# Expert phase of a two-layer vision transformer: weights, table of tiles and first gathers moved into phase one, biases added on TensorE

## The chip, the cores and the metric

The program runs on one core of one Trainium2 chip. The metric is the device time of one execution in microseconds (us), and of several runs the median. The engines are named PE or TensorE (matmul), DVE or VectorE, ACT or ScalarE, POOL or GpSimd, and SP or SyncE, which here only issues DMAs.

## The reference

64 images of 3x96x96 become 36 tokens each of 256 features (2304 tokens in all). Layer 0 has an attention of 16 heads with re-mixed heads and a feed-forward of 8 decision trees; layer 1 has an attention of 16 heads and a mixture of experts. All is float32. The change lies around the mixture of experts:

```python
logits = xf @ gate_w + gate_b                    # 16 experts, 2304 tokens
top_vals, top_idx = top_k(softmax(logits), 2)
h = einsum('td,edh->teh', xf, w1) + b1           # 256 -> 352 per expert
g = einsum('td,edh->teh', xf, w3) + b3
y = einsum('teh,ehd,te->td', silu(h) * g, w2, cw) + cw @ b2
z = silu(xf @ sw1 + sb1) * (xf @ sw3 + sb3) @ sw2 + sb2   # shared expert
return y + z
```

Only the two chosen experts of each token have a weight in `cw`, so the kernel computes just these.

## The kernel before, in words

**Phase one** runs over 8 blocks (r = 0 to 7) of 8 images, 288 tokens each. Per block it makes the embedding, the attention of layer 0, the trees, the attention of layer 1, the shared expert and the routing. Each engine has a written order, `PE_ORDER`, `ACT_ORDER`, `DVE_ORDER`, `POOL_ORDER` and `SP_ORDER`. Each name in it is a step; `>` after a name means that the step runs for the next block, `<` for the one before, `<<` for two before. `rounds` goes through the order once per round, so in a round past the last block only steps with `<` are left. The tail of the last block is what `<<` steps of block 7 do: `sh0` to `sh5` and `up0` to `up5` (shared expert), `lg` and `lh` (gate, top two), `rk` (rank of each token within its expert; `ranks` adds to `load`, the running count by expert), `shP0`, `shP1`, `shT` and `shN` (last sum, written to `out`).

The engines meet by semaphores. The scatters of `rk` on GpSimd write, for each token and choice, the token's number and gate weight into the DRAM table `slots`; each expert has a region of it. The normed tokens are stored in DRAM as `token_x` by SP's step `sh0`.

The SBUF tensor `we` holds the 16 experts' weights (17.4 MB in all). Most of phase one's own tensors are carved out of the same space: experts 0 to 10 (`EARLY`) lie under the first layer's attention tensors, 11 to 13 (up to `MIDDLE`) under the trees' weights, 14 and 15 under layer 1's projection and the gate. SP reads the first two pieces after its last round (L457, L461) and the third at the start of phase two (L1360). All 17.4 MB therefore come after the last `out` write.

**Between the phases** all engines meet: the block of phase one ends and that of phase two begins.

**Phase two** first makes a table of tiles on VectorE from `load`: counts rounded up to 128 rows per expert, the offsets of the experts by a small matmul, then for each of 51 tiles its expert and its first row in `slots`, worked out on one partition (`tilei`). Then it goes over 51 tiles of 128 slots. For tile t:

- SP loads 128 slots and the two biases of the tile's expert, spread over 128 partitions (352 KB), at most six tiles ahead; from the seventh tile on it waits for the scatter of six tiles before (L1368, L1370).
- GpSimd gathers the tile's token rows by an indirect DMA (L1383), three tiles ahead, and scatters the result with accumulation onto `out` (L1392). Each scatter waits for the one before, since both may touch the same row.
- TensorE transposes the rows (L1431), multiplies with w1 and w3 (`up`, L1436), transposes the activation (L1446) and multiplies with w2 (`down`, L1456). b2 is a row of w2, with a column of ones.
- ScalarE copies transposes out of PSUM (L1488, L1494), computes tanh (L1501) and scales the result by the gate weight (L1513).
- VectorE adds the bias to each product out of PSUM (`hb` L1558, `gb` L1563), and forms silu (L1560) and the product (L1566).

Setup before block 0 is a chain of VectorE steps, among them clears of the eight PSUM banks (L965); it goes on when the small inputs, loaded on ScalarE's queue, are there (L970).

## Time and profile before

| | us |
|---|---|
| runs | 1693.90, 1688.69, 1691.53 |
| median | 1691.53 |
| the profiled execution, its own time | 1689.11 |
| its span, first to last instruction | 1687.2 |

| engine | busy us | share |
|---|---|---|
| PE matmul | 1383.5 | 82% |
| PE weight load | 994.3 | 59% |
| DVE | 802.7 | 48% |
| ACT | 591.6 | 35% |
| POOL | 438.4 | 26% |

The mean granted TensorE clock is 0.919 of full speed. A busy share is an average over stages with different limits. A row of the timeline gives the start, the duration, the engine and line, output and input, and in brackets how long the engine was idle before and what ended that; rows of one kind in a run are merged (x8). A float32 matmul shows as two or more PE instructions. The chain of waits follows the last instruction back to what released each.

### The profile page before, as it was taken

What the parts mean: (1) busy time and instruction counts of PE and PEld (TensorE: products, weight loads), DVE (VectorE), ACT (ScalarE), POOL (GpSimd) and SP (SyncE); (2) the same over time, 40 slices, a digit from 0 to 9 for tenths busy, and PEclk for the clock granted to TensorE, in tenths of its full rate; (3) what the DMA queues carried; (4) which work ended last, traced back from release to release, by engine and by line L of the source; (5) the groups of instructions that cost most, each with busy time, mean ns of one, the idle gap of its engine ahead of it and who ended that gap; (6) DMA issues with size and microseconds to landing.
All of it is one profiled execution on the core that took longest, in us unless ns stands there. A gap on an engine that the chain in (4) does not pass through costs nothing. (4 is left out here: it accounts for less than half of the span.)

```text
span 1687.2 us, 28424 instructions
## 1 busy us (share of the span) xinstructions
PE 1383.5 (82%) x10717; PEld 994.3 (59%) x10717; DVE 802.7 (48%) x2127; ACT 591.6 (35%) x1269; POOL 438.4 (26%) x314
## 2 busy tenths in 40 slices
PE   2677898998999899899989989996867158777774
PEld 2545676766767676676766667665545035555542
DVE  3242555574574566457357555734433123332331
ACT  1322524542462354346245335522421013222321
POOL 0050420141142224205023320510011024444443
PEclk9788898999999899999989989996987579999998
DMA  7200000010000001000000000000000854444443
GB/s 266 99 22 0 1 22 1 9 29 1 9 8 22 2 9 29 2 8 9 22 8 9 22 1 9 8 1 8 8 1 8 348 171 104 104 104 104 100 98 57
DMA packets 37696, 77.78 MB, mean 46 GB/s; under 512 B 13671, under 2 KB 25031, under 8 KB 34188
## 3 DMA queue, kind: packets, MB, share of 16 engines
q1 hardware_dynamic: 24470, 62.29, 11.6%
q0 software_dynamic: 11328, 13.42, 4.2%
q8 instruction: 88, 1.44, 0.4%
q10 hardware_dynamic: 1766, 0.27, 0.1%
q14 instruction: 44, 0.36, 0.1%
HBM read 64.52 MB, written 12.05 MB: 45 GB/s over the span
## 5 line engine op out<-in xcount | busy, mean ns | idle before, releaser
L547 ACT ACTIVATE we<-bank 128x288 f32<-128x288 f32 (+3 forms) x400 | 182.3, 499 | 254.2 <-PE bank L764 91.3
L695 PE MATMUL bank<-xTB,we 128*128 128x288 f32 x704 | 214.4, 442 | 27.2 <-DVE big L1150 23.3
L527 POOL TENSOR_TENSOR var<-var,const 100x36 f32<-100x36 f32 x32 | 199.8, 6244 | 58.6 <-DVE we L1105 57.9
L695 PEld LDWEIGHTS bank<-xTB,we 128*128 128x128 f32 x704 | 135.0, 205 | 76.7 <-DVE big L1150 24.3
L1436 PE MATMUL bank<-we,xgT 128*128 x408 | 140.5, 468 | 1.2 <-ACT xgT L1488 1.2
L764 PE MATMUL bank<-we 128*128 128x288 f32 x512 | 135.5, 417 | 1.6 <-ACT we L547 1.6
L695 PE MATMUL bank<-big,we 128*128 128x288 f32 x512 | 125.5, 406 | 0.0
L778 PE MATMUL bank<-we 128*101 128x512 f32 x256 | 120.6, 599 | 1.9 <-ACT we L547 1.7
L1558 DVE TENSOR_TENSOR hb<-bank,bias 128x352 f32<-128x352 f32 x51 | 26.7, 524 | 198.2 <-PE bank L1436 198.2
L1392 POOL DMA_INDIRECT out<-yx,slot x51 | 81.3, 1595 | 148.2 <-DMA out<-yx,slot 122.8
L695 PE MATMUL bank<-we 128*128 128x288 f32 x448 | 115.3, 416 | 0.6 <-ACT we L547 0.6
L695 PE MATMUL bank<-xTB,w_sh 128*128 128x288 f32 (+1 forms) x384 | 111.4, 435 | 3.0 <-ACT xTB L547 1.6
L695 PEld LDWEIGHTS bank<-big,we 128*128 128x128 f32 x512 | 96.7, 190 | 28.4 <-issue 2.3
L764 PEld LDWEIGHTS bank<-we 128*128 128x128 f32 x512 | 96.7, 194 | 27.3 <-ACT we L547 2.2
L1431 PE MATMUL bank<-const,xg 128*128 128x128 f32 x102 | 22.7, 306 | 106.8 <-DMA xg<-token_x,slot 106.8
L695 PEld LDWEIGHTS bank<-we 128*128 128x128 f32 x448 | 86.4, 196 | 23.9 <-issue 0.8
L1130 DVE SCALAR_TENSOR_TENSOR big<-bank,const,zb 128x288 f32<-128x288 f32 x128 | 66.3, 518 | 70.0 <-PE bank L730 63.4
L1436 PEld LDWEIGHTS bank<-we,xgT 128*128 128x128 f32 x408 | 75.1, 195 | 28.4 <-issue 3.7
L502 POOL TENSOR_SCALAR rsB<-mvB 96x3 f32<-96x3 f32 x16 | 4.2, 265 | 335.8 <-DVE mvB L993 335.8
L1431 PEld LDWEIGHTS bank<-const,xg 128*128 128x128 f32 x102 | 11.6, 146 | 131.7 <-DMA xg<-token_x,slot 86.5
L547 ACT ACTIVATE zb<-bank,b_tree 128x288 f32<-128x288 f32 x128 | 63.0, 492 | 71.1 <-DVE big L1130 37.9
L695 PEld LDWEIGHTS bank<-xTB,w_sh 128*128 128x128 f32 (+1 forms) x384 | 68.4, 191 | 28.1 <-DVE big L1190 3.7
(166 smaller groups left out, 2235.5 us busy)
## 6 DMA issues: line engine op xcount, KB each, us to landing
bias<-in_b_e SPq DMA_DIRECT2D x51, 352.0 KB, 3.6
we<-in_we SPq DMA_DIRECT2D x1, 11968.0 KB, 32.0
we<-in_patches SPq DMA_DIRECT2D x8, 864.0 KB, 5.7
we<-in_we SPq DMA_DIRECT2D x1, 3264.0 KB, 39.4
we<-in_w_qkv SPq DMA_DIRECT2D x1, 3072.0 KB
token_x<-xB SPq DMA_DIRECT2D x8, 288.0 KB, 2.7
out<-big SPq DMA_DIRECT2D x8, 288.0 KB, 2.6
we<-in_we SPq DMA_DIRECT2D x1, 2176.0 KB, 37.5
```

Source lines behind the costliest of these rows:

```text
L502: nc.gpsimd.tensor_scalar(mid, var_ap, 1.0, eps, ALU.mult, ALU.add).then_inc(done.sem, 1)
L527: nc.gpsimd.tensor_tensor(var[:, 2, :], var[:, 1, :], minus[0:SP2, 0:L], ALU.pow).then_inc(mix_rstd.sem, 1)
L547: nc.scalar.activation(dst, src, ACT.Identity, **kw).then_inc(sem.sem, 1)
L695: last = nc.tensor.matmul(dst, weight[0:n, k, cols], x[0:n, k, :], start=k == 0, stop=k == chunks - 1)
L764: last = nc.tensor.matmul(bank[c % 2][:, 0:TB], w_qkv[:, k, c * 128:(c + 1) * 128], images[:, k, :, 0:L], start=k == 0, stop=k == DC - 1)
L778: last = nc.tensor.matmul(bank[n][0:VR, :], xTA[:, k, 2 * SLOT * p:2 * SLOT * p + VR], w_qkv[:, k, 2 * INNER + 512 * n:2 * INNER + 512 * ( ...
L1130: v.scalar_tensor_tensor(big[:, e, :], bank[7][:, 0:TB], C("right")[:, e % 2:e % 2 + 1], zb[:, e % 2, :], ALU.is_equal, ALU.mult).then_inc ...
L1392: nc.gpsimd.indirect_dma_start(out=out_dram, out_offset=bass.IndirectOffsetOnAxis(ap=slot[:, x.j, 0:1].bitcast(I32), axis=0), in_=yx[:, x. ...
L1431: last = nc.tensor.transpose(x_bank[:, m * 128:(m + 1) * 128], xg[:, x.j, m * 128:(m + 1) * 128], ident)
L1436: last = nc.tensor.matmul(dst, xgT[:, x.k, m, :], weight(e, 128, a + m * INTER, INTER), start=m == 0, stop=m == DC - 1)
L1558: v.tensor_tensor(hb[:, x.k, :], z1_bank[x.b], bias[:, x.j, 0:INTER], ALU.add).then_inc(hb_ready, 1)
```

## The change

Six things change.

1. **Weights.** SP's three reads of expert weights become steps of its order: the first 11 experts when block 7's tokens are turned for the trees, three more when its tree output is copied out, the last two when its `load` is final.
2. **Table of tiles.** It is made at the end of block 7 by steps `count`, `place` and `list` on TensorE and VectorE, with the tiles on 51 partitions instead of along one; `list` turns two columns into rows by two small matmuls.
3. **First slots and gathers.** SP loads the slots of tiles 0 to 5, GpSimd gathers tiles 0 to 2, before phase one's block ends. `slot` has 12 buffers instead of 6. `hM` and `xB` of phase one now lie in the gather buffer `xg`.
4. **Biases.** In setup the 16x704 biases are split into three bf16 parts (the value, its remainder, the remainder of that) and stored in DRAM; phase two reads all of them once as `bias`, 3 partitions by 16 experts by 704.
5. **Adding them.** `up` starts each accumulation with a bf16 matmul of `ones3` (3x128) with the expert's three parts; the loads of biases by tile, `hb` and `gb` go, and ScalarE's tanh and VectorE's two products read the PSUM banks.
6. **Waits.** TensorE reuses the banks of z1 after `silu_done` and of z3 after `a_ready`. Before its first tile it waits for the weights, for `bias_in` and for `made`.

```diff
-        PE_ORDER = """... rk<< T0 sh3<< up2<< sh4<< up3<< S2 T1 up4<< sh5<< outX< up5<< M0 ...
+        PE_ORDER = """... rk<< T0 sh3<< up2<< sh4<< count<< up3<< S2 T1 up4<< place<< sh5<< outX< up5<< list<< M0 ...
-        DVE_ORDER = """T0 up3<< up4<< U0 up5<< T1 ...
+        DVE_ORDER = """T0 up3<< count<< up4<< place<< U0 up5<< list<< T1 ...
-        POOL_ORDER = """M0 M1 M2 M3 patch> leafN< ln2> outN ln3> rk<< o1N<"""
-        SP_ORDER = """load> sh0< shN<"""
+        POOL_ORDER = """M0 M1 M2 M3 patch> leafN< ln2> outN ln3> rk<< gather<< o1N<"""
+        SP_ORDER = """load> prefetch< prefetch_more< sh0< prefetch_rest< slots<< shN<"""
...
+                if s == "prefetch_rest" and r == NB - 1:
+                    sp.wait_ge(ranked.sem, ranked.at(r, 2 + NT))
+                    sp.dma_start(we[:, MIDDLE:, :], dram["we"][MIDDLE:, :, :].rearrange("e p n -> p e n")).then_inc(we_in, 16)
+                if s == "slots" and r == NB - 1:
+                    sp.wait_ge(placed, PLACED)
+                    sp.wait_ge(scattered.sem, scattered.at(NB, 0))
+                    for t in range(XG):
+                        queue.load(sp, t)
...
+                        sp.wait_ge(made, SPLIT)
+                        sp.dma_start(bias_parts, parts.rearrange("e k n -> e (k n)")).then_inc(parts_out, 16)
                         sp.wait_ge(small_in, 16 * len(small))
...
-            steps("prefetch", NB - 1)
-            steps("prefetch_more", NB - 1)
...
+                if s == "gather" and r == NB - 1:
+                    pool.wait_ge(x_saved.sem, x_saved.at(NB, 0))
+                    for t in range(AHEAD):
+                        queue.gather(nc, t, pool_passed)
...
+            act.dma_start(b32, dram["b_e"]).then_inc(b_in, 16)
             for dst, src in small:
...
+                if s == "count" and r == NB - 1:
+                    pe.wait_ge(ranked.sem, ranked.at(r, 2 + NT))
+                    nc.tensor.matmul(bank[0][0:E_, 0:128], load[:, :], C("ones", TT), start=True, stop=True).then_inc(counted, 1)
+                if s == "place" and r == NB - 1:
+                    pe.wait_ge(placed, 3)
+                    nc.tensor.matmul(bank[1][0:TT, 0:E_], padded[:, 0:TT], C("below16", E_), start=True, stop=True).then_inc(offsets, 1)
+                if s == "list" and r == NB - 1:
+                    pe.wait_ge(placed, 9)
+                    for k in range(2):
+                        last = nc.tensor.matmul(bank[0][0:1, 64 * k:64 * k + TILES], place[:, k:k + 1], ident[0:TILES, 0:TILES],
+                                                start=True, stop=True)
+                    last.then_inc(listed, 1)
...
+            dve.wait_ge(b_in, 16)
+            for k in range(3):
+                step(v.tensor_copy(parts[:, k, :], b32))
+                if k < 2:
+                    step(v.tensor_tensor(b32, b32, parts[:, k, :], ALU.subtract))
+            assert n[0] == SPLIT
+            dve.wait_ge(parts_out, 16)
             dve.wait_ge(small_in, 16 * len(small))
...
+            def table(s):
+                start, off = C("start", TILES), bank[1][0:TILES, 0:E_]
+                if s == "count":
+                    dve.wait_ge(counted, 1)
+                    put(v.tensor_scalar(counti, bank[0][0:E_, 0:128], 127.0, None, ALU.add))
+                    put(v.tensor_scalar(counti, counti, 7, 7, ALU.arith_shift_right, ALU.logical_shift_left))
+                    put(v.tensor_copy(padded, counti))
+                if s == "place":
+                    dve.wait_ge(offsets, 1)
+                    put(v.tensor_scalar(reach, off, start, None, ALU.is_le))
+                    put(v.tensor_reduce(place[:, 0:1], reach[:, 1:E_], X, ALU.add))
...
         @block.sync
         def _(sp):
-            sp.dma_start(we[:, MIDDLE:, :], dram["we"][MIDDLE:, :, :].rearrange("e p n -> p e n")).then_inc(we_in, 16)
-            sp.wait_ge(placed, PLACED)
-
-            def tile(x):
-                if x.has(6):
-                    sp.wait_ge(y_added, (x.t - 5) * 16)
-                row = sp.value_load(tilei[0:1, 1, x.t:x.t + 1], min_val=0, max_val=SLOT_ROWS - 128)
-                sp.dma_start(slot[:, x.j, :], slots[bass.ds(row, 128), :]).then_inc(slot_in[x.j], 16)
-                e = sp.value_load(tilei[0:1, 0, x.t:x.t + 1], min_val=0, max_val=E_ - 1)
-                sp.dma_start(bias[:, x.j, :], dram["b_e"][bass.ds(e, 1), :].rearrange("a n -> (a n)").partition_broadcast(128)).then_inc(bias_in[x.j], 16)
+            sp.dma_start(bias[:, :, :], bias_parts.rearrange("e (k n) -> k e n", k=3)).then_inc(bias_in, 16)
+            for t in range(XG, TILES):
+                if t >= SLOT_RING:
+                    sp.wait_ge(y_added, (t - SLOT_RING + 1) * 16)
+                queue.load(sp, t)
...
             def up(x, e, a, dst, done):
+                b = 0 if a == 0 else INTER
+                nc.tensor.matmul(dst, ones3[:, :], bias[:, bass.ds(e, 1), b:b + INTER].rearrange("k a n -> k (a n)"), start=True, stop=False)
                 for m in range(DC):
                     last = nc.tensor.matmul(dst, xgT[:, x.k, m, :], weight(e, 128, a + m * INTER, INTER),
-                                            start=m == 0, stop=m == DC - 1)
+                                            start=False, stop=m == DC - 1)
...
-                nc.scalar.activation(ax[:, x.k, 0:INTER], hb[:, x.k, :], ACT.Tanh, scale=0.5).then_inc(tanh_done, 1)
+                nc.scalar.activation(ax[:, x.k, 0:INTER], z1_bank[x.b], ACT.Tanh, scale=0.5).then_inc(tanh_done, 1)
...
             def tile(x):
-                dve.wait_ge(bias_in[x.j], (x.round + 1) * 16)
-                dve.wait_ge(z1_done, x.t + 1)
-                v.tensor_tensor(hb[:, x.k, :], z1_bank[x.b], bias[:, x.j, 0:INTER], ALU.add).then_inc(hb_ready, 1)
                 dve.wait_ge(tanh_done, x.t + 1)
-                v.scalar_tensor_tensor(ax[:, x.k, 0:INTER], ax[:, x.k, 0:INTER], 1.0, hb[:, x.k, :],
+                v.scalar_tensor_tensor(ax[:, x.k, 0:INTER], ax[:, x.k, 0:INTER], 1.0, z1_bank[x.b],
                                        ALU.add, ALU.mult).then_inc(silu_done, 1)
                 dve.wait_ge(z3_done, x.t + 1)
-                v.tensor_tensor(gb[:, x.k, :], z3_bank[x.b], bias[:, x.j, INTER:], ALU.add).then_inc(gb_ready, 1)
                 dve.wait_ge(silu_done, x.t + 1)
-                dve.wait_ge(gb_ready, x.t + 1)
-                v.tensor_tensor(ax[:, x.k, 0:INTER], ax[:, x.k, 0:INTER], gb[:, x.k, :], ALU.mult).then_inc(a_ready, 1)
+                v.tensor_tensor(ax[:, x.k, 0:INTER], ax[:, x.k, 0:INTER], z3_bank[x.b], ALU.mult).then_inc(a_ready, 1)
```

## Rows read from the trace of the kernel before

**Rows 1.** The chain that ended last, by line, from the page

```profile
DMA out<-yx,slot 14%; DMA slot<-slots 2%; PE bank L1436 1%; PE bank L1456 0%; DMA xg<-token_x,slot 0%; PE bank L1431 0%; POOLq L163 0%; POOLq L1277 0%; PE bank L1446 0%; DVE axT L1551 0%; DVE reach L1540 0%; DVE reach L1545 0%; DVE tile_ L1546 0%; ACT yx L1513 0%; DVE tile_ L1542 0%
```

**Rows 2.** Timeline, phase boundary: start us, us, engine, line, operation, out<-in, idle before

```profile
1311.49 0.86 PE L702 MATMUL bank<-const,soft 128*96 128x128 f32 x6 [0.59 <-ACT soft L547]
...
1321.58 0.59 PE L1410 MATMUL bank<-const,load 96*16 96x128 f32 x2 [9.23 <-PEq L179]
...
1365.87 0.66 PE L1431 MATMUL bank<-const,xg 128*128 128x128 f32 x2 [42.33 <-DMA xg<-token_x,slot]
```

**Rows 3.** Windows: length, busy PE PEld DVE ACT POOL, granted clock, DMA share, GB/s

```profile
1313.00:1365.00 52.00, 1.09 (x4) 0.53 (x4) 7.41 (x16) 0.00 (x0) 3.84 (x4) 0.51 0.98 392
...
1377.00:1405.00 28.00, 28.00 (x121) 19.65 (x121) 12.06 (x24) 10.88 (x25) 11.96 (x9) 1.00 0.36 83
```

**Rows 4.** Chain in order of time: start us, us, what

```profile
1445.48 5.41 DMA out<-yx,slot
...
1451.74 5.02 DMA out<-yx,slot
```

**Rows 5.** Timeline of PE, two tiles of the loop

```profile
1377.26 1.35 PE L1436 MATMUL bank<-we,xgT 128*128 x4
...
1381.68 1.35 PE L1436 MATMUL bank<-we,xgT 128*128 x4
```

**Rows 6.** Timeline of POOL, first and last scatters and one gather

```profile
1378.78 1.64 POOL L1392 DMA_INDIRECT out<-yx,slot  x1 [12.62 <-ACT yx L1513]
...
1380.72 0.99 POOL L1383 DMA_INDIRECT xg<-token_x,slot  x1 [0.30 <-issue]
...
1383.44 1.59 POOL L1392 DMA_INDIRECT out<-yx,slot  x1 [1.73 <-DMA out<-yx,slot]
...
1389.61 1.59 POOL L1392 DMA_INDIRECT out<-yx,slot  x1 [2.82 <-DMA out<-yx,slot]
...
1654.68 1.58 POOL L1392 DMA_INDIRECT out<-yx,slot  x1 [2.69 <-DMA out<-yx,slot]
...
1660.62 1.59 POOL L1392 DMA_INDIRECT out<-yx,slot  x1 [2.58 <-DMA out<-yx,slot]
...
1679.03 1.55 POOL L1392 DMA_INDIRECT out<-yx,slot  x1 [3.11 <-DMA out<-yx,slot]
```

**Rows 7.** Timeline of SP's queue, loads of slots and biases

```profile
1357.82 0.34 SPq L1368 DMA_DIRECT2D slot<-slots  x1
...
1358.92 0.34 SPq L1370 DMA_DIRECT2D bias<-in_b_e  x1
...
1384.41 0.34 SPq L1370 DMA_DIRECT2D bias<-in_b_e  x1
...
1655.66 0.34 SPq L1370 DMA_DIRECT2D bias<-in_b_e  x1
```

**Rows 8.** Timeline of setup and round 0

```profile
14.12 2.29 DVE L970 TENSOR_SCALAR we<-we,g_ln 128x256 f32<-128x256 f32 x6 [5.34 <-DMA b_gate<-in_b_gate]
...
18.58 0.29 DVE L982 CAST toward<-th 128x256 bf16<-128x256 f32 x1
...
35.31 0.41 ACT L547 ACTIVATE we<-bank 128x288 f32<-128x288 f32 x1 [3.83 <-PE bank L695]
...
38.22 0.41 ACT L547 ACTIVATE we<-bank 128x288 f32<-128x288 f32 x1 [2.50 <-PE bank L695]
```

**Rows 9.** DMA issues of the page: times issued, KB each, us to landing

```profile
token_x<-xB SPq DMA_DIRECT2D x8, 288.0 KB, 2.7
...
slot<-slots SPq DMA_DIRECT2D x51, 1.0 KB, 1.7
```

**Rows 10.** Timeline of PE in the last block's tree

```profile
1210.91 0.29 PE L730 MATMUL bank<-dec,toward 128*128 128x288 bf16 x1
...
1211.03 1.13 PE L695 MATMUL bank<-xTB,we 128*128 128x288 f32 x4
...
1212.00 0.29 PE L730 MATMUL bank<-dec,toward 128*128 128x288 bf16 x1
```

More of the change, by code:

```diff
@@ L106, in constants @@
     put("minushalf", np.full((128, L), -0.5))
-    put("starts", np.tile(128 * np.arange(TILES), (128, 1)))
+    put("start", 128 * r[:, None])
     put("token", np.tile(r[:, None] + TT * np.arange(NT) - TB, (1, 2)))
@@ L154, in program @@
         we_in = semaphore("we_in")
-        phase1(nc, dram, out_dram, bank, we, we_in, load, const, C, token_x, slots, semaphore)
-        phase2(nc, dram, out_dram, bank, we, we_in, load, C, token_x, slots, semaphore)
+        queue = Queue(sb("slot", [128, SLOT_RING, 2]), sb("xg", [128, XG, D]), sb("tilei", [1, 2, TILES], I32), slots, token_x, semaphore)
+        phase1(nc, dram, out_dram, bank, we, we_in, load, const, C, queue, bias_parts, semaphore)
+        phase2(nc, dram, out_dram, bank, we, we_in, C, queue, bias_parts, semaphore)
 def wait_apart(eng, sem, value, passed):
@@ L163, in wait_apart, with __init__, load, gather @@
     eng.sem_inc(passed, 1)
+class Queue:
+    def __init__(self, slot, xg, tilei, slots, token_x, semaphore):
+        self.slot, self.xg, self.tilei, self.slots, self.token_x = slot, xg, tilei, slots, token_x
+        self.slot_in = [semaphore(f"slot_in{i}") for i in range(SLOT_RING)]
+        self.xg_in = [semaphore(f"xg_in{i}") for i in range(XG)]
+    def load(self, sp, t):
+        j = t % SLOT_RING
+        row = sp.value_load(self.tilei[0:1, 1, t:t + 1], min_val=0, max_val=SLOT_ROWS - 128)
+        sp.dma_start(self.slot[:, j, :], self.slots[bass.ds(row, 128), :]).then_inc(self.slot_in[j], 16)
+    def gather(self, nc, t, passed):
+        j = t % SLOT_RING
+        wait_apart(nc.gpsimd, self.slot_in[j], (t // SLOT_RING + 1) * 16, passed)
+        nc.gpsimd.indirect_dma_start(
+            out=self.xg[:, t % XG, :], out_offset=None, in_=self.token_x,
+            in_offset=bass.IndirectOffsetOnAxis(ap=self.slot[:, j, 0:1].bitcast(I32), axis=0)).then_inc(self.xg_in[t % XG], 16)
 class Signal:
@@ L174, in at, with phase1 @@
         return rnd * self.per + (self.start + k)
-def phase1(nc, dram, out_dram, bank, we, we_in, load, const, C, token_x, slots, semaphore):
+def phase1(nc, dram, out_dram, bank, we, we_in, load, const, C, queue, bias_parts, semaphore):
+    slots, token_x = queue.slots, queue.token_x
     ctx = ExitStack()
@@ L1195, in steps @@
                     ranks(r)
+                if s in ("count", "place", "list") and r == NB - 1:
+                    table(s)
                 if s == "shN":
@@ L1378, in gather @@
             def gather(x):
-                pool.wait_ge(slot_in[x.j], (x.round + 1) * 16)
-                if x.has(6):
-                    pool.wait_ge(xg_turned, x.t - 5)
-                pool.sem_inc(pool_passed, 1)
-                nc.gpsimd.indirect_dma_start(
-                    out=xg[:, x.j, :], out_offset=None, in_=token_x,
-                    in_offset=bass.IndirectOffsetOnAxis(ap=slot[:, x.j, 0:1].bitcast(I32), axis=0)).then_inc(xg_in[x.j], 16)
+                if x.has(XG):
+                    pool.wait_ge(xg_turned, x.t - XG + 1)
+                queue.gather(nc, x.t, pool_passed)
             def add(x):
@@ L1400, in tile @@
                     add(x.before())
-            for t in range(AHEAD):
-                gather(Tile(t))
             tiles(pool, tile)
@@ L1408, in _ @@
         def _(pe):
-            nc.tensor.matmul(bank[0][0:E_, 0:128], load[:, :], C("ones", TT), start=True, stop=True).then_inc(counted, 1)
-            pe.wait_ge(placed, 3)
-            nc.tensor.matmul(bank[1][0:TT, 0:E_], padded[:, 0:TT], C("below16", E_), start=True, stop=True).then_inc(offsets, 1)
-            pe.wait_ge(placed, PLACED)
+            pe.wait_ge(made, 1)
             pe.wait_ge(we_in, 16 * 3)
+            pe.wait_ge(bias_in, 16)
             last_e = [None]
@@ L1490, in turned_a @@
             def turned_a(x):
+                if not x.has(1):
+                    act.wait_ge(made, 4)
                 act.wait_ge(a_turned, x.t + 1)
```

121 lines of the change are left out of this document (59 added, 62 removed).

## The prediction, made before the changed kernel was run

> **What bounds the kernel now.** I read the page first. TensorE is busy 82% of the span, but the chain that ended last names the scatters of phase two, `out<-yx,slot`, with 14% of the span, and next to nothing of TensorE [rows 1]. So there are two places, and the lines of phase two are read for each.
>
> The first is the boundary. In order of time, phase one's last TensorE work is at 1311.49. SP then issues the out write and the weights of the experts, 17.4 MB in three pieces; phase two opens at 1321.5, and the table is made one small step after another on VectorE. The slot and bias loads that follow it stand in the queue behind the weights (the engines are 98% busy at 392 GB/s), so the first transpose is at 1365.87 [rows 2, 3]. TensorE does about 1 us of work in 52.
>
> The second is the loop of 51 tiles. Its chain repeats: a scatter that adds rows to the output takes about 5.2 us (here 5.41, from 1445.48 to 1450.89), then it is some 0.8 us until GpSimd has started the next (1451.74), which must wait for the one before: 6.0 us a tile [rows 4]. TensorE does one tile in 4.43 us when nothing is late (start of `L1436` at 1377.26, again at 1381.68) [rows 5]. So TensorE has a quarter of slack and the scatter sets the end.
>
> What the scatter's 5.2 us are made of is seen by comparing scatters with different company [rows 6]. The first starts at 1378.78; the second, released by its landing, at 1383.44. Less the 0.83 us between landing and start it took 3.83 us, with a gather (1380.72) beside it and no bias load: SP issued none between 1358.92 and 1384.41 [rows 7]. The second had slot, bias and gather beside it and took 6.17 - 0.83 = 5.34. At the end, the scatter at 1654.68 still had the last bias load (1655.66) beside it, and the next began 5.94 us later; the ones from 1660.62 to 1679.03 have none, and their four intervals are 4.60 us in the mean. So the 352 KB bias load costs its scatter about 1.4 us, a gather costs it little.
>
> **The change, part by part.** The sum is made against the profiled execution, 1689.11 us, of which 1687.2 are span; that is 2.4 below the median of the runs.
>
> *Setup.* Bias parts are made before round 0: five dependent VectorE operations on 16x704. A cast of 128x256 took 0.29 us [rows 8], so I take 0.75 each with their waits 3.9 us: from 8.8 (14.12 less the 5.34 of idle: the last bank is cleared) to 12.7. SP's store then takes 0.4 to issue and 2.7 to land, as token_x's [rows 9]: 15.9. VectorE resumed at 14.12 before, held by the last small load [rows 8]. Its chain leads to TensorE's first work, so +1.8 us (between 0.4, the added issue on ACT's queue alone, and 4).
>
> *Weights during the last block.* The first 11 experts' load now stands behind the out write of round 6 in SP's queue, three more wait for leafP of the last round, the last two for its load update. The last block still runs its tree at 1211 and ends at 1311 [rows 2, 10]; 17.4 MB at 392 GB/s need 44 us, so all have landed before the end. They are moved past token_x's last store, the scatters into slots and the out write, none of which then finds the queue full. Do they slow the engines beside them? While the start's weights came in, one group of 12 matmuls of 288 columns took the 2.91 us between two ScalarE copies (35.31, 38.22) [rows 8]; with the queues empty, four took 0.97 (1211.03 to 1212.00) [rows 10], 12 of them 2.91. So 0; as the upper bound 10% of those 44 us, 4 us.
>
> *Table in the last block.* It adds three TensorE steps and ten VectorE steps. In phase two the first of these matmuls took 0.59 us as a pair [rows 2]; the wide VectorE steps on one partition become 51 rows by 16, as short as the others, ten steps of some 0.2 us. They stand between VectorE's `up` steps, which wait for TensorE's and ScalarE's, and I expect most of them in that idle time; without it all ten come on top, 2 us. TensorE's three steps and a short wait for `placed` do come on top: +1.0 us (0.4 for the matmuls alone, 3 with all).
>
> *Head of phase two.* What is left is this. Phase one ends 2.8 us later. After the out write (1313.5) SP issues six slot loads; load follows load by 1.1 us where the queue is empty (1357.82, 1358.92) [rows 7], so the sixth is out at 1320.4. The third is issued near 1317.1, lands 1.7 later [rows 9], GpSimd's third gather starts 0.8 after that and has been issued at 1320.6. The barrier opens 0.5 later, at 1321.1 (before at 1321.5, with TensorE's first work at 1321.58 [rows 2]), so the phases change hands hardly earlier than now. The 0.5 is an estimate between 0 and 1. TensorE then waits for the resident bias, a 67 KB load issued there: 0.3 + 2.7 us. First transpose at 1324.1 + 2.8 = 1326.9 against 1365.87: 39.0 us gained. The clears of ax, axT and the bank (1.7 us) lie beside that load. What is late next is exactly this bias load; the gathers landed before.
>
> *The loop.* Bias loads and two VectorE additions go; two 3-row bf16 matmuls of 352 columns are added per tile. Nearest row: the bf16 path matmul of 288 columns is followed by the next matmul 0.12 us after its start although its own row is 0.29 long, and its weight load of 0.10 is hidden [rows 10]. So 352/288 x 0.12 = 0.147 us, twice, is 0.29; the other end is the row's whole length, 0.29 x 352/288 = 0.35 each, 0.70. I take the first, since the followers' starts are what count: TensorE's tile is 4.43 + 0.29 = 4.72 us. The scatter chain without bias is 3.83 + 0.83 = 4.66. The two are level; TensorE is the bound by a hair, and with both so close some jitter shows: 4.75 us a tile. GpSimd's own turn (1.6 scatter, 0.8, 1.0 gather, 0.8) is 4.2 and fits. ScalarE's tanh from the bank instead of `hb`, and VectorE's two operands from the bank instead of `hb` and `gb`, keep their 0.5 us; neither engine is half busy. The z banks are freed by silu and a, two tiles ahead of their need: 0.
>
> No row of this kernel has a matmul of three rows. One could price it by its contraction rows, next to nothing; then TensorE's tile stays 4.43, the scatter chain binds at 4.66, and the sum is 48 x 0.09 = 4 us better, 1585. The Trainium skill (TensorE: Matmul & The Clock Gate, the table "Why this matters for your kernels") says that a single matmul with few contraction rows takes as long as one with 128; by that rule 1589 stands and the matmuls on the bias are as dear as full ones.
>
> The 50 steps from first to last scatter took 1679.03 - 1378.78 = 300.2 us. After: 48 at 4.75 and the last two, where TensorE is through, at 4.6: 237.2. Gain 63.0. The ramp from first transpose to first scatter, 12.9 us now (TensorE is at its 1.2 GHz level when it starts, granted clock 0.51 up to 1365 [rows 3]), gets 0.5 longer through four bias matmuls; the last 8.2 us stay.
>
> **Sum.** 39.0 + 63.0 - 0.5 = 101.5 us. Span 1687.2 - 101.5 = 1585.7; with the 1.9 around it 1587.6. Runs scatter about that by the 5 us shown before; the runs' median stood 2.4 above the profiled one, I add about half of it: **1589**.
>
> **Rivals.**
> *A, only the bytes come back.* If the bias load costs the scatter no more than the time its bytes need, 360 KB at 392 GB/s = 0.9 us, the scatter takes 4.3 and the tile 5.1: 50 x 5.1 = 255, 18 us worse than my sum, 1607. For it: scatter and gather still share the engines, and slot loads remain. Against: the 3.83 us of the first scatter. The Trainium skill (DMA: Bandwidth & Descriptors, "Anatomy of one DMA") gives a DMA about 2.0 us fixed plus bytes at 436 GB/s, which would put the bias load's share of the engines at 0.83 us, an estimate; the rows' 1.4 us is more than that. Chance 0.14.
>
> *B, TensorE pays the whole row for a bias matmul.* 4.43 + 0.70 = 5.13 a tile, again about 18 us: 1607. Its rows cannot be told from A's by the time, but by TensorE being busy without gaps. Chance 0.13.
>
> *C, it does not do what it says.* Scatters stay at 5.2 since the gather and the index traffic make them so; only the head is gained: 1689.1 - 39 + 0.5 = 1651. Against it stand the scatters from 1660.62, though these lack the gather as well. Chance 0.05.
>
> *D, slower: TensorE's clock.* With almost no idle time left the granted clock is lowered for most of phase two to the 1.2 GHz level: 9.44 us a tile, 48 x 4.7 = 225 us more, 1813. It decides from a tile of 4.75 + 101.5/48 = 6.9 us on, that is with nearly half the loop at the low level. Against: at 1377 to 1405 TensorE was busy 28.00 of 28 us at clock 1.00 [rows 3]; the low clock lies where it idles. Chance 0.02.
>
> **How the numbers follow.** Mine 0.66, A 0.14, B 0.13, C 0.05, D 0.02. My own case spans 1580 (tile 4.68, small tails) to 1600; A and B with their parts reach 1612. The range is 1578 to 1612; C, D and half the edges are outside. A change of 0.3% is about 5 us, what this kernel's measurement tells from nothing. Faster 0.97, same 0.01, slower 0.02.
>
> **What would show it.** Head: first transpose near 1327, released by the bias load's landing, weights all landed by 1303, DMA low at 1313. Loop: scatters of 3.8 us; the starts of the first expert matmuls of two tiles 4.7 apart; TensorE's idle before the transposes of xg near 0. If TensorE is still released by the gather's landing in every tile, the scatter binds (A or C); if TensorE has no gaps and a tile is above 4.9, B; if the clock is under 0.9 in the loop, D. Setup: VectorE resumes at 16 instead of 14. I am wrong if the first transpose is later than 1335 or the tile is outside 4.6 to 4.9.

## The result: 1613.7 us, where 1589 had been predicted

The changed kernel takes 1613.68 us (median of 4 runs, 1612.21 to 1613.75); the kernel before, on the same chip, 1691.71 (4 runs, 1688.69 to 1693.9). The ratio is 0.9538, 95% interval 0.9521 to 0.9554: 78 us gained, of 101.5 expected. It is just above the top of the range, 1612.

The page of the profile of the changed kernel (1613.75 us, span 1611.9), the chain that ended last, by line; one group from its list of groups (executions, busy us, mean ns, then the idle time before and what ended most of it); and one row of its DMA list (KB each, us to landing):

```profile
PE bank L1520 9%; PE bank L1542 4%; PE bank L1518 2%; PE bank L1532 1%; PE bank L1513 1%; DMA out<-yx,slot 0%; DMA bias<-bias_parts 0%; POOLq L1391 0%; ACT xgT L1574 0%; ACT yx L1601 0%; POOLq L170 0%
...
L1479 POOL DMA_INDIRECT out<-yx,slot x51 | 80.9, 1587 | 131.6 <-ACT yx L1601 108.2
...
out<-yx,slot POOLq DMA_INDIRECT x51, 3.8
```

The scatter, 14% of the span in [rows 1], is gone from the chain; it lands in 3.8 us, and GpSimd now waits for ScalarE's copy (108.2 of 131.6 us), that is, for TensorE's tile. TensorE has become the bound of the loop. The windows say the same of the steady part (length, busy time of PE, PEld, DVE, ACT, POOL, then granted clock, share of the DMA engines, GB/s), to be held against [rows 3]:

```profile
1345.00:1590.00 245.00, 245.00 (x1009) 156.58 (x1008) 49.94 (x97) 81.63 (x193) 120.81 (x94) 1.00 0.32 51
```

TensorE is busy all 245 of 245 us, at its 2.4 GHz level (granted clock 1.00). Where a tile's time lies is in the timeline of PE and, below it, of its weight loads (start, length, engine, line, operation, out<-in, idle before); it answers to [rows 5]:

```profile
1378.33 0.32 PE L1518 MATMUL bank<-bias,ones 3*128 x1
1378.58 1.45 PE L1520 MATMUL bank<-we,xgT 128*128 x4
1379.86 0.49 PE L1532 MATMUL bank<-const,ax 128*128 128x128 f32 x3
1380.29 0.32 PE L1518 MATMUL bank<-bias,ones 3*128 x1
1380.53 1.45 PE L1520 MATMUL bank<-we,xgT 128*128 x4
1381.82 0.38 PE L1513 MATMUL bank<-const,xg 128*128 128x128 f32 x2
1382.04 1.46 PE L1542 MATMUL bank<-we,axT 128*128 x6
1383.43 0.32 PE L1518 MATMUL bank<-bias,ones 3*128 x1
...
1378.32 0.09 PEld L1518 LDWEIGHTS bank<-bias,ones 3*128 3x128 bf16 x1 [0.33 <-issue]
1378.57 0.89 PEld L1520 LDWEIGHTS bank<-we,xgT 128*128 128x128 f32 x4 [0.16 <-issue]
```

From one bias matmul after `down` to the next it is 1383.43 - 1378.33 = 5.10 us, not 4.72. A bias matmul is followed by the next after 0.25 us, not 0.147. The weight loads tell why that could be: the load for the matmul at 1378.58 starts at 1378.57. Nothing of it was done under the bias matmul before it, and the weight load shows 0.16 us of idle time for which the profile has no wait.

The boundary, timelines of SP's queue, POOL, DVE and PE, against [rows 2]:

```profile
1318.45 0.35 SPq L541 DMA_DIRECT2D out<-big  x1
1319.98 6.38 SPq L185 DMA_DIRECT2D slot<-slots  x6
1330.53 0.31 SPq L1458 DMA_DIRECT2D bias<-bias_parts  x1
...
1325.11 0.94 POOL L191 DMA_INDIRECT xg<-token_x,slot  x1 [0.30 <-issue]
1331.27 0.94 POOL L191 DMA_INDIRECT xg<-token_x,slot  x1 [5.21 <-POOLq L210]
...
1330.62 0.17 DVE L1612 MEMSET ones<- 3x128 bf16 x1 [12.20 <-PEq L210]
...
1334.91 0.66 PE L1513 MATMUL bank<-const,xg 128*128 128x128 f32 x2 [17.68 <-DMA bias<-bias_parts]
```

SP had issued its last slot load at 1326.36, and yet all engines pass to phase two together only at 1330.5. Then the bias load takes 4.1 us (1330.53 to 1334.64). The first transpose is 31.0 us sooner than before, where 39.0 had been expected.

With the setup and the end of the kernel:

```profile
14.28 1.90 DVE L1049 TENSOR_SCALAR we<-we,g_ln 128x256 f32<-128x256 f32 x5 [2.03 <-DMA bias_parts<-big]
...
1301.13 0.37 SPq L508 DMA_DIRECT2D we<-in_we  x1
...
1603.69 1.55 POOL L1479 DMA_INDIRECT out<-yx,slot  x1 [2.91 <-DMA out<-yx,slot]
```

Against the sum of the prediction (its own time 1587.6, measured 1613.75, 26.2 more):

| piece | predicted | measured | over |
|---|---|---|---|
| up to the out write | 1316.3 | 1318.45 | 2.1 |
| out write to the last slot load issued | 6.9 | 7.9 | 1.0 |
| from there to phase two | 0.7 | 4.2 | 3.5 |
| bias load, first transpose | 3.0 | 4.4 | 1.4 |
| first transpose to first scatter | 13.4 | 14.2 | 0.8 |
| first to last scatter | 237.2 | 254.6 | 17.4 |
| last scatter to the end | 8.2 | 8.2 | 0 |

So two things are to be explained: 17.4 us of the loop, and a barrier 3.5 us late.

### The profile page after: what moved, and what is told of

The parts are those of the page before. It is cut to its first block and busy times, and to the rows that moved or that the text cites. A ratio compares the mean times of both kernels' runs of the same rounds, so it can differ in the third digit from the quotient of the medians.

```text
span 1611.9 us, 28292 instructions
## 1 busy us (share of the span) xinstructions
PE 1417.4 (88%) x10823; PEld 1003.4 (62%) x10823; DVE 753.6 (47%) x2030; ACT 590.0 (37%) x1269; POOL 438.7 (27%) x314
## 5 line engine op out<-in xcount | busy, mean ns | idle before, releaser
L1520 PE MATMUL bank<-we,xgT 128*128 x408 | 150.0, 491 | 0.0
L836 PE MATMUL bank<-we 128*101 128x512 f32 x256 | 124.2, 614 | 1.9 <-ACT we L604 1.7
L1479 POOL DMA_INDIRECT out<-yx,slot x51 | 80.9, 1587 | 131.6 <-ACT yx L1601 108.2
L1619 DVE SCALAR_TENSOR_TENSOR ax<-ax,bank 128x352 f32<-128x352 f32 x51 | 26.6, 522 | 162.7 <-ACT ax L1589 162.7
L1520 PEld LDWEIGHTS bank<-we,xgT 128*128 128x128 f32 x408 | 70.1, 191 | 38.8 <-issue 17.6
L575 POOL TENSOR_SCALAR var<-var 100x36 f32<-100x36 f32 x32 | 8.5, 265 | 274.0 <-DVE var L1176 274.0
L555 POOL TENSOR_SCALAR rsA<-mvA 96x3 f32<-96x3 f32 x24 | 4.7, 194 | 286.3 <-DVE mvA L1072 167.6
```

The costliest lines, as they stand in the source:

```text
L836: last = nc.tensor.matmul(bank[n][0:VR, :], xTA[:, k, 2 * SLOT * p:2 * SLOT * p + VR], w_qkv[:, k, 2 * INNER + 512 * n:2 * INNER + 512 * ( ...
L1479: nc.gpsimd.indirect_dma_start(out=out_dram, out_offset=bass.IndirectOffsetOnAxis(ap=slot[:, x.s, 0:1].bitcast(I32), axis=0), in_=yx[:, x. ...
L1520: last = nc.tensor.matmul(dst, xgT[:, x.k, m, :], weight(e, 128, a + m * INTER, INTER), start=False, stop=m == DC - 1)
L1619: v.scalar_tensor_tensor(ax[:, x.k, 0:INTER], ax[:, x.k, 0:INTER], 1.0, z1_bank[x.b], ALU.add, ALU.mult).then_inc(silu_done, 1)
```

## The experiments on the loop

**Without the bias matmuls, and with a fixed address.** The first leaves the biases out, the second adds expert 0's biases for all.

```diff
 # no_bias_mm
-                nc.tensor.matmul(dst, ones3[:, :], bias[:, bass.ds(e, 1), b:b + INTER]..., start=True, stop=False)
                 for m in range(DC):
...
-                                            start=False, stop=m == DC - 1)
+                                            start=m == 0, stop=m == DC - 1)
 # static_bias
-                nc.tensor.matmul(dst, ones3[:, :], bias[:, bass.ds(e, 1), b:b + INTER]..., start=True, stop=False)
+                nc.tensor.matmul(dst, ones3[:, :], bias[:, 0:1, b:b + INTER]..., start=True, stop=False)
```

> The changed kernel without the two bias matmuls of a tile (the biases of the experts are left out of the result); all else, the resident bias load too, stays. Measured for the changed kernel: 5.11 us a tile with TensorE busy without a gap, own time 1613.7. Theory 1, the two bias matmuls are the whole rise of TensorE's tile from 4.43 to 5.11: TensorE's tile falls to 4.43 and the scatter chain (3.83 + 0.83) sets the end at 4.66 a tile; 50 tiles at 0.45 less give 22 us, about 1591. Rival, something else of the change (operands read from PSUM, fewer waits, the clock) makes TensorE's tile longer: the tile stays near 5 and the time over 1605.

> The bias matmul reads the biases of expert 0 for every tile (so the result has other biases), by a fixed address; no register enters its address. Theory R, the 0.25 us from a bias matmul to the next one (0.147 by its columns) is the work of the sequencer on the register address: spacing 0.15, tile 4.75 to 4.9, time 1597 to 1603. Theory L, the weight load of the float32 matmul behind it is not hidden behind so short a matmul: no change, 5.11 a tile, 1614.

Without them: 1594.54 us (one run, before 1691.26 on the same chip); 50 steps from 1346.91 to 1584.71 are 4.76 each. The waits of POOL in that kernel's loop:

```profile
POOL out L1479 <- DMA out<-yx,slot: 72.7, 39, 3.2
```

The row reads: us waited in all, times, longest. With TensorE relieved, the scatter's own chain binds, at 4.76, the 4.75 that the prediction had for the loop (its rows had given 4.66 for this chain). So the scatter half of the prediction holds, and 17 us of the loop are the price of the bias matmuls. The fixed address changes nothing: 1612.29 us, 5.09 per tile, spacing 0.25 still. The register in the address isn't the cause.

**Bias matmul last in its group, and twice.**

```diff
 # bias_last: behind the four expert matmuls of its group
+                    nc.tensor.matmul(dst, xgT[:, x.k, m, :], weight(...), start=m == 0, stop=False)
+                last = nc.tensor.matmul(dst, ones3[:, :], bias[...], start=False, stop=True)
 # bias_twice: a second one right behind the first (the bias is added twice)
                 nc.tensor.matmul(dst, ones3[:, :], bias[...], start=True, stop=False)
+                nc.tensor.matmul(dst, ones3[:, :], bias[...], start=False, stop=False)
```

> Bias matmul as the last of each accumulation instead of the first; what follows it is a transpose with its shorter weight load (0.14 against 0.19 us). Theory L, the load exposed behind a short matmul is the cost: part of it goes, tile 4.75 to 4.95, time 1597 to 1606. Theory R (register address), or a fixed cost of a three-row or bf16 matmul wherever it stands: 5.1 a tile, 1614.

> Every bias matmul is issued twice in a row (biases are then added twice). Theory L: the second costs only its columns, 0.15 to 0.16 us, since its own weight load is short (0.09) and the long load is exposed once: tile 5.11 + 0.31 = 5.42, time about 1629. Theory R or a fixed price per bias matmul: each costs 0.25 to 0.34, tile 5.6 to 5.8, time 1638 to 1648.

bias_last: 1608.65 us, 5.01 per tile; the spacing behind the bias matmul is again 0.25. Its place is worth only 0.08 us a tile. That fits neither expectation (4.75 to 4.95 by theory L, 5.1 by theory R): the cost goes with the matmul, and the length of the weight load behind it is a small part of it. bias_twice: 1629.69 us, 5.38 per tile. Its timeline of PE shows what one more costs:

```profile
1443.01 0.32 PE L1518 MATMUL bank<-bias,ones 3*128 x1
1443.17 0.31 PE L1519 MATMUL bank<-bias,ones 3*128 x1
1443.41 1.45 PE L1521 MATMUL bank<-we,xgT 128*128 x4
```

From the first to the second it is 0.16 us, close to the 0.147 that the prediction had for the columns; from the second to the expert's matmul 0.24. And 50 x 2 x 0.147 = 14.7 us is the whole of what the loop got longer (5.38 - 5.09 = 0.29 a tile). So the columns were priced right (theory L had 5.42 and 1629 for this run), and a fixed cost comes with the passage between the two kinds of matmul. What of the kind matters, the rows, bf16, or the common bank, stayed open: theory G was the rows.

**The same matmul with 128 rows, and with 32.**

```diff
-        bias = sb("bias", [3, E_, 2 * INTER], BF16)
-        ones3 = sb("ones3", [3, 128], BF16)
+        bias = sb("bias", [128, E_, 2 * INTER], BF16)    # or 32
+        ones3 = sb("ones3", [128, 128], BF16)            # or 32
...
+                sp.dma_start(bias[3:128, e0:e1, :], dram["no_bias"][:, e0:e1, :]).then_inc(bias_in, 16)   # two pieces: experts 0 and 1, then the rest
```

> The changed kernel with ones and biases over 128 partitions instead of three; rows 3 to 127 of the bias table are zeros, read from DRAM, so the sum is the same and each bias matmul contracts over 128 rows like the expert matmuls around it. Theory G: what a bias matmul costs beyond its columns (0.15 us) is the switch between a matmul of 128 rows and one of three, about 0.1 us on entering and 0.1 on leaving, because the next weights are then not brought in under the running matmul. Then the spacing from the bias matmul to the next is 0.15 instead of 0.25, a tile costs TensorE 4.43 + 2 x 0.15 = 4.73, the chain of the scatters (4.76 per tile in the kernel without bias matmuls) sets the pace, and the loop is 50 x (5.09 - 4.76) = 16.5 us shorter. The larger load of the biases (2.9 MB) comes ahead of the first transpose and takes some 7 us instead of 4.1, so the head is about 3 us longer: about 1600. Rival (the cost is the change from bf16 to fp32, or two matmuls into one bank): spacing 0.25 and 5.09 per tile as before, about 1617.

> As the kernel with 128 rows, with ones and biases over 32 partitions. If theory G holds through a difference in the number of rows as such, 32 rows cost what three cost: spacing 0.25, 5.09 per tile, about 1614. If what costs is a count that is no multiple of 32, spacing 0.15 and 4.76 per tile, about 1598.

The timelines of PE and of its weight loads with 128 rows:

```profile
1439.97 0.31 PE L1520 MATMUL bank<-bias,ones 128*128 x1
1440.12 1.34 PE L1522 MATMUL bank<-we,xgT 128*128 x4
1441.30 0.49 PE L1534 MATMUL bank<-const,ax 128*128 128x128 f32 x3
1441.63 0.31 PE L1520 MATMUL bank<-bias,ones 128*128 x1
...
1444.48 0.31 PE L1520 MATMUL bank<-bias,ones 128*128 x1
...
1439.97 0.93 PEld L1522 LDWEIGHTS bank<-we,xgT 128*128 128x128 f32 x4
```

and with 32 rows:

```profile
1369.62 0.49 PE L1534 MATMUL bank<-const,ax 128*128 128x128 f32 x3
1370.05 0.32 PE L1520 MATMUL bank<-bias,ones 32*128 x1
1370.30 1.45 PE L1522 MATMUL bank<-we,xgT 128*128 x4
...
1370.29 0.89 PEld L1522 LDWEIGHTS bank<-we,xgT 128*128 128x128 f32 x4 [0.16 <-issue]
```

With 128 rows the next weights are loaded from 1439.97 on, the moment the bias matmul starts, and its matmul follows after 0.15; with 32 rows the load starts at 1370.29 with the matmul, after the same 0.16 of waiting as with three. Same type, same bank, same columns: the number of rows decides it. A tile of TensorE is 1444.48 - 1439.97 = 4.51 us. The 0.59 to the 5.10 of the changed kernel can be followed in the two kernels' timelines: at each of the two bias matmuls the follower comes 0.10 sooner (0.15, not 0.25), the four expert matmuls behind it take 1.18 and not 1.28, and what stands ahead of it (the transposes of ax) takes 0.33 and not 0.43. The loop follows: the 50 steps (1369.30 to 1605.11) are 4.72 each, against 5.12 with 32 rows (1374.63 to 1630.41). The Trainium skill (TensorE: Matmul & The Clock Gate, "Architectural detail: the array is 16× 32×32, not 1× 128×128") says that TensorE's queue can take a weight load ahead of a matmul under way. The trace agrees between matmuls of 128 rows, and shows that it doesn't happen from one of 3 or 32 rows to one of 128.

Any difference in the number of rows, as theory G had it, is too wide. The last two of the six matmuls of `down` have 97 rows, and the bias matmul of 128 rows stands behind them (weight loads of the kernel with 128 rows):

```profile
1443.83 0.41 PEld L1544 LDWEIGHTS bank<-we,axT 97*128 97x128 f32 x2
1444.27 0.10 PEld L1520 LDWEIGHTS bank<-bias,ones 128*128 128x128 bf16 x1
```

The load of the bias matmul starts 0.21 us ahead of its matmul at 1444.48, and the six matmuls of `down` follow each other at an even 0.22 us, those of 97 rows too. So 3 and 32 rows cost the 0.3 us, 97 don't; what lies between 32 and 97 was not measured.

The 4.51 also shows that the tile of 4.43 in the kernel before held a wait. Its two bias matmuls are worth 0.30, yet it is only 0.08 more. The rest is in the transposes of xg and in `down`, which have the same instructions in both: 0.33 + 1.40 us before, 0.22 + 1.30 here. `down` reads `axT`, the turned activation, which ScalarE copies out of PSUM. The kernel before (first two rows), and the kernel before with fewer bias loads, `before_six_bias` below, in a tile whose xg came late:

```profile
1379.67 0.47 ACT L1494 ACTIVATE axT<-bank 128x384 f32<-128x384 f32 x1
1380.28 1.16 PEld L1456 LDWEIGHTS bank<-we,axT 128*128 128x128 f32 x6 [0.18 <-issue]
...
1445.05 0.47 ACT L1496 ACTIVATE axT<-bank 128x384 f32<-128x384 f32 x1
1445.96 1.49 PE L1458 MATMUL bank<-we,axT 128*128 x6
```

Before, the copy ends at 1380.14, the weight load of `down` starts 0.14 later, together with its matmul, and `down` takes 1.40. In the other kernel's tile the copy ended at 1445.52, 0.44 ahead of `down`, and the same six matmuls take 1.32; in the tile just before it, where the copy ended 0.14 ahead of the load, it is 1.40 again. So waiting for ScalarE's copy cost TensorE about 0.2 us a tile. The copy stands behind tanh, and tanh stood behind VectorE's `hb`, which the change removed: with 128 rows the copy ends at 1442.34 and `down` starts at 1443.18.

The two kernels' times, 1615.03 and 1640.45 (one run each, before 1688.55), are not better, since both missed in another place: the loads that bring the zero rows took over 25 us where 7 had been expected. The windows during those loads (columns as above):

```profile
1331.00:1356.00 25.00, 0.00 (x0) 0.00 (x0) 0.72 (x2) 0.00 (x0) 1.37 (x2) 0.50 0.36 126
```

```profile
1333.00:1360.00 27.00, 0.00 (x0) 0.00 (x0) 0.73 (x2) 0.00 (x0) 1.40 (x2) 0.50 0.12 36
```

With rows 3 to 127 (125 partitions, the first) the DMA engines are 36% busy at 126 GB/s, with rows 3 to 31 (29 partitions) 12% at 36 GB/s, though the second moves four times less. These figures hold the slot loads and gathers too. The zero rows alone, from issue to landing of both pieces, are an estimated 106 GB/s (2.82 MB from 1330.12 to 1356.75) and 23 GB/s (0.65 MB from 1332.15 to 1360.56). The Trainium skill (DMA: Bandwidth & Descriptors, "Why a DMA increments its semaphore by 16 and not by 1") says that a DMA is spread over the largest number of engines up to 16 that divides the slowest dimension of both its sides. By that rule it would be 5 engines of 16 for 125 rows and one for 29, 31% and 6% busy, an estimate; the windows agree, with 5 and 6 points more in which the other transfers lie.

**Does the bias load slow the scatter before?** The prediction had this from a comparison of rows; here it is the only thing taken away from the kernel before.

```diff
             def load...(x):   # SP, per tile
+                if x.has(6):
+                    return
                 sp.dma_start(bias[:, x.j, :], dram...)
...
-                dve.wait_ge(bias_in[x.j], (x.round + 1) * 16)
+                dve.wait_ge(bias_in[x.j], 16)
```

> The kernel before, with the bias row of a tile loaded for the first six tiles only and those six buffers used again for all others (so the bias added from the seventh tile on is that of an earlier tile). Nothing of TensorE's work changes. Prediction's theory of the scatter: it is the bias load beside each scatter that made it take 5.2 us; without it scatters take about 3.8 and the period falls from 6.05 to the chain's 4.66 to 4.76: 50 x 1.3 = 65 us less, about 1626. Rival (what shortened the scatters in the changed kernel is something else of the phase): scatters stay at 5.2 and the time at 1690.

1623.98 us (one run), before 1690.91: 67 us. The row of its profile page:

```profile
out<-yx,slot POOLq DMA_INDIRECT x51, 3.8
```

In the kernel before the same row has 5.2 us, and the 50 steps (1377.78 to 1614.02) are 4.72 each, 6.0 before. Rivals A and C, which saw part or all of the 5.2 us elsewhere, are out: the bias load cost 1.28 us a tile, and not the 0.9 of its bytes. The prediction set beside it 0.83 us from the Trainium skill (DMA: Bandwidth & Descriptors, "Anatomy of one DMA"); that section's fit is for DMAs issued by GpSimd, while the bias load is issued by SP, and the measured cost is above it.

## The experiments on the boundary

The barrier is the meeting of all engines between the phases. Theory H: it is GpSimd's gathers ahead of the barrier that hold it.

```diff
 # slots_early
-        SP_ORDER = """load> prefetch< prefetch_more< sh0< prefetch_rest< slots<< shN<"""
+        SP_ORDER = """load> prefetch< prefetch_more< sh0< prefetch_rest< slots< shN<"""
 # gathers_p2
-                if s == "gather" and r == NB - 1:
-                    pool.wait_ge(x_saved.sem, x_saved.at(NB, 0))
-                    for t in range(AHEAD):
-                        queue.gather(nc, t, pool_passed)
...
         def _(pool):                      # phase two
...
+            for t in range(AHEAD):
+                queue.gather(nc, t, pool_passed)
```

> The changed kernel with the reads of the first slots issued on SyncE's queue ahead of the last block's store of the output rather than behind it. Theory H: the barrier between the phases opens some 4.5 us after GpSimd's last gather is issued, and the gathers stand behind the last slot read. Slots earlier by about 5 us or more let the gathers follow the last token store at once, the barrier then opens with SyncE's own last instruction, and the first transpose comes some 5 us sooner: about 1609. Rival (the barrier waits for SyncE's out write, whatever GpSimd does): first transpose unchanged, 1614.

> The changed kernel with the first gathers issued by GpSimd behind the barrier instead of ahead of it. Theory H: GpSimd's end of its block takes some 4.5 us after its last transfer because it is then still occupied with it; without gathers ahead of the barrier the barrier opens about 4 us sooner (ahead of the bias load), the gathers come then behind it, beside the bias load that takes 4.1 us, and the first transpose moves by -4 to 0 us: about 1611. Rival (the barrier itself costs this much whatever was issued): the barrier opens at the same distance from SyncE's last slot read (4.2 us), and the time is 1614 or more.

slots_early took 1608.28 us, gathers_p2 1608.43 (before 1688.55, one run each; that is 3 us below the 1691.71 above, so these times alone would say little of 5 us, and the timelines decide). The timeline of POOL and SP's queue with the early slots:

```profile
1320.28 0.43 SPq L541 DMA_DIRECT2D out<-big  x1
1324.36 0.29 SPq L1458 DMA_DIRECT2D bias<-bias_parts  x1
...
1318.93 0.95 POOL L191 DMA_INDIRECT xg<-token_x,slot  x1 [0.30 <-issue]
1325.09 0.94 POOL L191 DMA_INDIRECT xg<-token_x,slot  x1 [5.21 <-POOLq L210]
```

and of SP's queue with the gathers behind the barrier:

```profile
1318.23 6.39 SPq L185 DMA_DIRECT2D slot<-slots  x6
1325.16 0.31 SPq L1454 DMA_DIRECT2D bias<-bias_parts  x1
```

with its first transpose:

```profile
1329.62 0.66 PE L1511 MATMUL bank<-const,xg 128*128 128x128 f32 x2 [14.14 <-DMA xg<-token_x,slot]
```

In the changed kernel phase two opened 1330.53 - 1326.05 = 4.48 us after GpSimd's last gather had been issued. With the slots early it is 1324.36 - 1319.88 = 4.48 again, and GpSimd's gap of 5.21 us is the same to the hundredth, though SP's queue is now in another order. (The expectation had the barrier open there with SP's own last instruction. It did not: that ended at 1320.71, and the barrier opened 3.6 us later.) With no gather ahead of the barrier it opens 1325.16 - 1324.62 = 0.54 after SP's last slot load, the 0.5 of the prediction. So the end of GpSimd's part of this phase comes some 4.5 us after its last gather has been issued, and the barrier waits for it; SP's part costs 0.5. The rivals (SP's out write, a fixed cost of the barrier) are out. What GpSimd does in that time the profile doesn't show. Either edit brings the first transpose to 1329.1 or 1329.6; in the second it is the gathers that it waits for.

**All of it together.** The parts of all experts stand under each other in 48 rows of one table, and the stationary operand picks the three rows of the tile's expert:

```diff
-        bias = sb("bias", [3, E_, 2 * INTER], BF16)
-        ones3 = sb("ones3", [3, 128], BF16)
+        bias = sb("bias", [128, 2 * INTER], BF16)
+        picks = sb("picks", [128, E_], BF16)      # 1 where row // 3 == expert
...
+                if a == 0 and x.t == 0:
+                    pe.wait_ge(bias_in, 48)
+                last = nc.tensor.matmul(dst, picks[:, bass.ds(e, 1)].broadcast_to([128, 128]), bias[:, b:b + INTER], start=False, stop=True)
```

> The changed kernel with three things joined. (1) The 3 x 16 bias parts stand in 48 partitions of one table of 704 columns, rows 48 to 127 zero, and the stationary operand of the bias matmul is one column of a 128 x 16 table of ones and zeros (three ones in the rows of the tile's expert) repeated 128 times: a matmul of 128 rows, 0.27 MB to load instead of 2.9. (2) The bias matmul comes last in its group and TensorE waits for the table only there. (3) The slots are read ahead of the last output store. By theory G the spacing from a bias matmul to the next is 0.15, and a tile 4.72 as with 128 rows before; by theory H and (2) the first transpose comes right behind the barrier, at about 1325 (1329.1 with the early slots alone, 1334.9 in the changed kernel). Sum: 1325 + 14 + 49 x 4.72 + 8.2 + 1.9 = 1580, with a slow clock in the first tiles up to 1586. Rival: the repeated column is read slowly by the weight load, or the scatters bound at 4.76 or more: 1588 to 1600.

> As the kernel with the packed bias table, with the table of ones and zeros written out 128 columns wide per expert (128 x 16 x 128, 0.5 MB) instead of one column repeated. If a repeated column costs nothing in a weight load, the loop is the same (4.72 per tile) and the time within 3 us of the other; if it does, this one has spacing 0.15 and the other has not.

It takes 1580.85 us (median of 4 runs, 1578.59 to 1583.45; before 1690.91): ratio 0.9348, interval 0.933 to 0.9366, 33 us better than the changed kernel. Timelines of PE and POOL:

```profile
1325.87 0.66 PE L1513 MATMUL bank<-const,xg 128*128 128x128 f32 x2 [8.04 <-PEq L210]
...
1329.59 0.50 PE L1523 MATMUL bank<-bias,picks 128*128 128x352 bf16 x1
...
1442.71 0.31 PE L1523 MATMUL bank<-bias,picks 128*128 128x352 bf16 x1
1442.86 0.49 PE L1534 MATMUL bank<-const,ax 128*128 128x128 f32 x3
...
1571.73 1.55 POOL L1481 DMA_INDIRECT out<-yx,slot  x1 [3.08 <-DMA out<-yx,slot]
```

The first transpose is released by the barrier itself, 0.2 us behind it, and no longer by the bias load, which lands under the first expert matmuls; the bias matmul is followed after 0.15. From the first scatter (1339.22) to the last it is 4.65 us a tile, where 4.72 had been expected. The time met the 1580 of the sum partly by luck: the sum has 49 tiles between these scatters where there are 50, which is 4.7 us too little, and the faster tile gave 3.5 of it back. POOL's waits from 1380 to 1560 are shared between the scatter's landing (39.9 us) and ScalarE's copy (25.5), so scatter and TensorE are nearly level. The table written out in full takes 1581.72 us (one run) with the same spacing of 0.15 and the same 0.10 of a weight load: reading one column 128 times costs the weight load nothing that can be seen. (Its loop is 4.70 a tile, with POOL waiting mostly for the scatter's landing, 58.5 us; its first scatter came 2.6 us sooner.)

## Why the prediction was wrong, step by step

- **What bounds it, boundary and scatter: right.** The scatter's 5.2 us came from the bias load beside it; it lands in 3.8 us without, shown from both sides (changed kernel and before_six_bias). TensorE became the bound, as said.
- **The bias matmul at 0.147 us: wrong, 17.4 of the 26.2 us.** The step "I take the first, since the followers' starts are what count" took the spacing from the bf16 path matmul of [rows 10], which has 128 rows like its neighbours. The columns are worth that (0.16 between two of a kind), but three rows between matmuls of 128 cost 0.3 us more each, spread over the matmuls ahead of it and behind it. Over two of them that is 0.59 a tile; the tile missed by 0.38 only because the next point took 0.21 back. This comes to the sum of rival B (5.13 a tile, measured 5.09) by another mechanism: it is not the length of the row that is paid, which with 128 rows is the same 0.31, but the passages between matmuls of few and of 128 rows. What the table of the Trainium skill cited there says of a single matmul, that few rows take as long as 128, agrees with the rows (0.32 and 0.31 long), but doesn't carry over to a stream: with 128 rows the matmul cost 0.15, with 3 or 32 rows 0.45.
- **TensorE's tile with the cheap bias matmul, 4.72: too high.** With 128 rows it is 4.51. The 4.43 taken from [rows 5] as a tile "when nothing is late" held 0.2 us in which TensorE waited for ScalarE's copy of the turned activation. The prediction let tanh "keep" its 0.5 us without `hb` and did not follow that everything behind tanh comes sooner.
- **The barrier 0.5 us after the third gather: wrong, 3.5 us.** It opens 4.48 after that gather. The 0.5 holds for SP, where GpSimd's last DMA is long past (gathers_p2). The change moved three gathers just ahead of the barrier, and the prediction followed their issue but put the end of GpSimd's part at nothing beyond it. (The gathers were issued 0.5 sooner against SP's slot loads than said, hence 3.5 and not 4.0.)
- **Bias load 3.0 us: 4.1, 1.4 over with the start of TensorE.** 66 KB into three partitions are not a 288 KB store into 96. That three rows keep it to few engines fits the loads of 29 and 125 rows; it wasn't measured by itself.
- **Slot loads: 1.0 over.** The first came 1.5 us after the out write, where the sum leaves 1.1 for it, and one of the five intervals was 1.55 us instead of 1.1.
- **Setup: +0.16 instead of +1.8.** Casts of 704 columns took 0.52 and subtractions 0.88, and the store's landing was waited for only 2.03 us. But the out write came 2.1 us later than said, 4.9 later than before. Of the 4.9, 0.4 had come by the first block's out write, 3.1 in the next six blocks, where none of the added steps runs, and 1.4 in the last (113.65 us from out write to out write, 112.21 before), which holds both the table, priced at 1.0, and the weights beside it, priced at 0. Six other kernels with the same phase one had the out write from 1316.34 to 1319.66 and the last block 0.8 to 1.4 longer than before, so part of the 3.1 is the spread of a single profile. The rest was not traced.
- **Weights during the last block, ramp, end: right in cost.** The last piece was issued at 1301.13, so the weights were not in by 1303 as said: the DMA engines are 79% busy from 1306 to 1309 and 3% after. That was still 9 us ahead of the out write and cost nothing. The ramp missed by 0.8 (the first two of its four bias matmuls ran at a granted clock of 0.53, the 1.2 GHz level, 0.40 from start to the follower's), the end by nothing.
- **Rival D: out.** The granted clock is 1.00 from 1345 to 1590.

## What to carry to other kernels

Price a small matmul by its neighbours: one of 3 or 32 rows among float32 matmuls of 128 cost 0.3 us on top of its columns, a float32 one of 97 nothing. See in the weight loads whether the next one starts ahead of its matmul. It can be cheaper to fill it to 128 rows with zeros, above all where the rows can hold what other steps need. A tile time read from a stretch where the engine looks busy can still hold a wait; compare the same instructions in two places before it is used as a floor. When work is moved ahead of a barrier, look which engine opens it last and what that engine has just issued.

## What the runs showed of the hardware that had not been expected

- A matmul of 3 or 32 rows among float32 matmuls of 128 costs 0.3 us beyond its columns at granted clock 1.00 (0.25 where it stood last in its group); the next weights are then not loaded under it (load start 0.01 us ahead of its matmul instead of 0.15). Behind 97 rows they are (0.21 ahead).
- Where GpSimd's last work of the phase is an indirect DMA, the barrier opened 4.48 us after its issue had ended, in the changed kernel, slots_early, rows128, rows32 and packed_early, to within 0.01 us.
- 2.82 MB loaded to 125 partitions came at about 106 GB/s, 0.65 MB to 29 partitions at about 23 GB/s (estimates from issue and landing); 66 KB to 3 partitions took 4.1 us.
- A bf16 stationary operand that is one column repeated 128 times loads in 0.10 us, as one written out.
